# Embedding buffers, deviations and casts rearranged in the mixer of a quantized tower kernel

## What was changed

The second embedding buffer is a parity of `emb3`: rows are gathered straight into it, and only the repeated first sequence is copied. The two deviations of the front come from one `pow` over two values per row (`var + eps` and `(1 + eps) var + eps^2`, formed on VectorE). The product y = scan x tanh moves from GpSimd to VectorE. The casts of A (`lhs`) and of y to bf16 move from VectorE to GpSimd. ScalarE takes the covariance right behind the second gates, and TensorE does the quadratic form before y. In the front, the scaled and swapped tiles now come before the projections. In the prologue the constants are waited for in three groups, and VectorE normalizes the first weight unit before them; the biases are worked out later. The diff is cut: renamed arguments, semaphores and the moved transposes' helpers are left out.

```diff
-        emb_next = sb("emb_next", [P, KT, 2, EMB])
-        emb3 = sb("emb3", [P, KT, 3, EMB])
+        emb3 = sb("emb3", [P, 2, KT, 3, EMB])
...
-            sp.dma_start(wc[:, :, 0:GATES], w_in_v).then_inc(consts_in, 16)
-            sp.dma_start(wc[:, :, GATES:GATES + D], w_skip_v).then_inc(consts_in, 16)
-            sp.dma_start(gamma_sb[:], gamma).then_inc(consts_in, 16)
-            sp.dma_start(beta_sb[:], beta).then_inc(consts_in, 16)
+            sp.dma_start(gamma_sb[:], gamma).then_inc(wi_in, 16)
+            sp.dma_start(beta_sb[:], beta).then_inc(wi_in, 16)
+            sp.dma_start(wc[:, :, 0:GATES], w_in_v).then_inc(wi_in, 16)
+            sp.dma_start(wc[:, :, GATES:GATES + D], w_skip_v).then_inc(ws_in, 16)
...
-                    pool.indirect_dma_start(emb_next[:, k, e, :], None, table,
+                    pool.indirect_dma_start(emb3[:, par, k, e, :], None, table,
                                             bass.IndirectOffsetOnAxis(ap=idx_now[:, e * KT + k:e * KT + k + 1], axis=0)
                                             ).then_inc(emb_in, 16)
 
-            def take_embeddings(p):
+            def repeat_first(p, par):
 
                 pool.wait_ge(emb_in, p * 2 * KT * 16 + 2 * KT * 16)
-                pool.tensor_tensor(emb3[:, :, 0:2, :], emb_next[:], one[:].unsqueeze(2).unsqueeze(3).to_broadcast([P, KT, 2, EMB]),
-                                   ALU.mult).then_inc(next_copied, 1)
-                pool.tensor_tensor(emb3[:, :, 2, :], emb_next[:, :, 0, :], one[:].unsqueeze(2).to_broadcast([P, KT, EMB]),
+                pool.tensor_tensor(emb3[:, par, :, 2, :], emb3[:, par, :, 0, :], one[:].unsqueeze(2).to_broadcast([P, KT, EMB]),
                                    ALU.mult).then_inc(emb3_ready, 1)
 
-            def rsqrt_pair(p):
-
-                base = p * 6
-                pool.wait_ge(var1_ready, p + 1)
-                pool.tensor_tensor(stat[:, 0], var1[:], eps[:], ALU.add).then_inc(rsqrt_step, 1)
-                pool.wait_ge(rsqrt_step, base + 1)
-                pool.tensor_tensor(stat[:, 1], stat[:, 0], neg_half[:], ALU.pow).then_inc(rsqrt_step, 1)
-                pool.wait_ge(rsqrt_step, base + 2)
-                pool.tensor_tensor(stat[:, 2], var1[:], stat[:, 1], ALU.mult).then_inc(rsqrt_step, 1)
-                pool.wait_ge(rsqrt_step, base + 3)
-                pool.tensor_tensor(stat[:, 3], stat[:, 2], stat[:, 1], ALU.mult).then_inc(rsqrt_step, 1)
-                pool.wait_ge(rsqrt_step, base + 4)
-                pool.tensor_tensor(stat[:, 4], stat[:, 3], eps[:], ALU.add).then_inc(rsqrt_step, 1)
-                pool.wait_ge(rsqrt_step, base + 5)
-                pool.tensor_tensor(stat[:, 5], stat[:, 4], neg_half[:], ALU.pow).then_inc(rsqrt_step, 1)
-                pool.wait_ge(rsqrt_step, base + 6)
-                pool.tensor_tensor(stat[:, 6], stat[:, 5], stat[:, 1], ALU.mult).then_inc(r12_ready, 1)
-
-            def scale_embeddings(p):
-
-                for which, r in ((1, 1), (0, 6)):
-                    if r == 6:
-                        pool.wait_ge(r12_ready, p + 1)
-                    pool.tensor_tensor(scaled[:, which], emb3[:, :, 0:2, :], stat[:, r].unsqueeze(3).to_broadcast([P, KT, 2, EMB]),
-                                       ALU.mult).then_inc(scaled_ready, 1)
-
-            def multiply_y(p, e):
-                pool.wait_ge(scan_done, 2 * p + e + 1)
-                pool.wait_ge(tanh_ready, 2 * p + e + 1)
-                pool.tensor_tensor(gate_y[:, e, :], mix[:, e, 3, :], gate_y[:, e, :], ALU.mult).then_inc(y_ready, 1)
-
-            def low_lhs(p, e):
+            def scale_embeddings(p, par):
+
+                pool.wait_ge(var2_ready, p + 1)
+                pool.tensor_tensor(r12[:], var2[:], neg_half[:], ALU.pow).then_inc(r12_ready, 1)
+                pool.wait_ge(r12_ready, p + 1)
+                for which in (1, 0):
+                    pool.tensor_tensor(scaled[:, which], emb3[:, par, :, 0:2, :],
+                                       r12[:, 1 - which].unsqueeze(3).to_broadcast([P, KT, 2, EMB]), ALU.mult).then_inc(scaled_ready, 1)
+
+            def split_lhs(p, e):
+                pool.wait_ge(scaled_sb, p + 1)
+                pool.wait_ge(swap_sb, p + 1)
+                pool.wait_ge(stage_free[e], p + 1)
+                pool.tensor_tensor(idx_seen[:], neg_one[:, 0:1], neg_one[:, 0:1], ALU.mult)
+                pool.tensor_scalar(x_sb[:, e, 0, :], lhs[:, e, :], 1.0, None, ALU.mult).then_inc(lhs_hi, 1)
                 pool.wait_ge(lhs_hi, 2 * p + e + 1)
                 pool.tensor_tensor(x_sb[:, e, 1, :], lhs[:, e, :], x_sb[:, e, 0, :], ALU.subtract).then_inc(lhs_lo, 1)
 
-            def low_y(p, e):
+            def split_y(p, e):
+                pool.wait_ge(y_ready, 2 * p + e + 1)
+                pool.tensor_tensor(idx_seen[:], neg_one[:, 0:1], neg_one[:, 0:1], ALU.mult)
+                pool.tensor_scalar(x_sb[:, e, 2, :], gate_y[:, e, :], 1.0, None, ALU.mult).then_inc(y_hi, 1)
                 pool.wait_ge(y_hi, 2 * p + e + 1)
                 pool.tensor_tensor(x_sb[:, e, 3, :], gate_y[:, e, :], x_sb[:, e, 2, :], ALU.subtract).then_inc(y_lo, 1)
 
             pool.wait_ge(idx_in, 16)
-            gather(0, 0)
-            gather(0, 1)
-            take_embeddings(0)
-            pool.wait_ge(emb3_ready, 1)
-            gather(1, 0)
-            gather(1, 1)
-            rsqrt_pair(0)
-            scale_embeddings(0)
-            pool.wait_ge(swap_ps, 1)
-            pool.wait_ge(scaled_ready, 2)
-            take_embeddings(1)
+            gather(0, 0, 0)
+            gather(0, 1, 0)
+            repeat_first(0, 0)
+            gather(1, 0, 1)
+            gather(1, 1, 1)
+            scale_embeddings(0, 0)
+            repeat_first(1, 1)
 
             def mixer_step(p, u, h, front, more):
+                for e in range(2):
+                    split_lhs(p, e)
                 if h == 1:
                     pool_scale(pool, u)
-                for e in range(2):
-                    low_lhs(p, e)
-                for e in range(2):
-                    multiply_y(p, e)
-                for e in range(2):
-                    low_y(p, e)
+                if more:
+                    pool.wait_ge(swap_ps, p + 1)
+                    pool.wait_ge(proj_ps, p + 1)
+                    pool.wait_ge(scaled_ready, 2 * p + 2)
+                    gather(p + 2, 0, h)
+                    gather(p + 2, 1, h)
+                if front:
+                    scale_embeddings(p + 1, 1 - h)
+                for e in range(2):
+                    split_y(p, e)
                 if h == 1:
                     pool_multiply(pool, u)
                     pool_change(pool, u)
-                if more:
-                    pool.wait_ge(emb3_ready, p + 2)
-                    gather(p + 2, 0)
-                if front:
-                    rsqrt_pair(p + 1)
-                    scale_embeddings(p + 1)
-                if h == 1:
                     pool_weight(pool, u)
                     pool_bias(pool, u)
                 if more:
-                    gather(p + 2, 1)
-                    pool.wait_ge(swap_ps, p + 2)
-                    pool.wait_ge(scaled_ready, 2 * p + 4)
-                    take_embeddings(p + 2)
+                    repeat_first(p + 2, h)
...
-            pe.wait_ge(consts_in, 8 * 16)
             pe.wait_ge(pool_const, 2 + NS)
 
-            for j in range(3):
-                for k in range(KD):
-                    last = pe.matmul(bank[0][:, j:j + 1], wc[:, k, j * S:(j + 1) * S], beta_sb[:, k:k + 1],
-                                     start=(k == 0), stop=(k == KD - 1))
-            last.then_inc(cin_ps, 1)
+            def gate_offsets():
+                pe.wait_ge(wi_in, 3 * 16)
...
-            transpose_embeddings(0)
-            mean(0)
+            gate_offsets()
             pe.wait_ge(wg_ready, 1)
             weight_means(PROJ_BANK, 0, GATES)
+            transpose_embeddings(0, 0)
+            mean(0, 0)
             covariance(0)
+            quadratic(0)
+            pe.wait_ge(ws_in, 16)
             weight_means(SKIP_BANK, GATES, GATES + D)
-            pe.wait_ge(cin_ready, 1)
-            quadratic(0)
             pe.wait_ge(wc_ready, 1)
-            project()
+            project(0)
+            swap(0)
...
-                pe.wait_ge(front_ready, p + 1)
+                pe.wait_ge(swap_sb, p + 1)
                 if front:
-                    mean(p + 1)
+                    mean(p + 1, 1 - h)
+                pe.wait_ge(proj_sb, p + 1)
+                pe.wait_ge(scaled_sb, p + 1)
                 for e in range(2):
                     for j in range(3):
                         pe.matmul(bank[GATE_BANK[e][j]][:], gate_w[:, e, j * S:(j + 1) * S], gate_x[:],
                                   start=True, stop=True).then_inc(gates_ps, 1)
                 if front:
-                    transpose_embeddings(p + 1)
+                    transpose_embeddings(p + 1, 1 - h)
```

(199 more changed lines are left out.)

## What the kernel has to compute

```python
embs = weight[x]                                        # x (16, 512), weight (8000, 64)
h = einsum('bsd,btd->bst', embs, embs) / sqrt(64)       # (16, 512, 512)

# mixer on v = _layernorm(h)
u = layernorm(v, gamma, beta)
gates = u @ W_in + b_in                                 # 3 x 128 columns: delta, b_proj, c_proj
alpha = sigmoid(delta); tc = tanh(c_proj)
hs[t] = (1 - alpha[t]) * hs[t-1] + alpha[t] * b_proj[t] # scan over the tokens
h = h + (hs * tc) @ W_out + b_out + v @ W_skip + b_skip

# MLP on z = _layernorm(h); q() rounds blocks of 64 weights to 31 levels,
# with the best of 16 shrunken scales by squared error
h = h + relu(z @ q(w_fc).T) ** 2 @ q(w_proj).T          # hidden 2048
```

## Baseline

| | |
|---|---|
| time, median of 3 runs | 1762.79 us (1759.31 to 1764.26) |
| the profiled execution's own time | 1760.49 us |
| its span | 1758.6 us |
| busy: PE / DVE / ACT / POOL | 1523.8 / 1251.2 / 1033.8 / 818.4 us |
| chain that ended last, by engine | DVE 32%, PE 25%, issue 21%, ACT 11%, POOL 9% |

### Its profile

The page is one execution under the profiler, slowest core; times in us unless marked ns, Lnnn a source line. Parts: engine busy times, 40 slices in busy tenths (PEclk is TensorE's granted clock), DMA queues, the critical chain, the costliest instruction groups (busy, mean ns, idle before and its releaser), DMA issues.

```text
span 1758.6 us, 20467 instructions
## 1 busy us (share of the span) xinstructions
PE 1523.8 (87%) x6524; PEld 710.6 (40%) x6524; DVE 1251.2 (71%) x1707; ACT 1033.8 (59%) x1361; POOL 818.4 (47%) x598
## 2 busy tenths in 40 slices
PE   4676767867898998999898989989989899999998
PEld 3343434433343434444343434434434344444443
DVE  4996979789778787778787877887788762232322
ACT  1865666666766666666757576767575733333332
POOL 4566686754253535354544444454535352222222
PEclk9898989988899999999999999999999999999999
DMA  3023232221243434343434333434433334444342
GB/s 108 2 89 114 90 113 90 87 72 55 74 158 141 155 145 161 149 160 134 156 131 155 143 144 156 156 141 149 164 147 147 144 150 155 157 155 173 142 180 102
DMA packets 59104, 230.56 MB, mean 131 GB/s; under 512 B 6192, under 2 KB 23088, under 8 KB 43184
## 3 DMA queue, kind: packets, MB, share of 16 engines
q1 hardware_dynamic: 40688, 212.12, 31.7%
q10 hardware_dynamic: 16320, 15.73, 2.9%
q0 software_dynamic: 2048, 2.10, 0.6%
HBM read 135.43 MB, written 94.50 MB: 131 GB/s over the span
## 4 chain that ended last, share of the span: by engine, by line
DVE 32%; PE 25%; issue 21%; ACT 11%; POOL 9%; DVEq 1%; ACTq 1%; DMA 0%; SPq 0%; POOLq 0%
DVE q_dif L359 10%; DVE err L364 7%; ACT q_left L308 6%; PE bank L849 4%; PE bank L853 4%; PE bank L850 4%; DVE res L1276 3%; POOL g_lo L639 3%; ACT mix L1049 3%; PE bank L837 2%; PE bank L839 2%; PE bank L838 2%; DVE g_hi L1269 2%; POOL emb_next L540 2%; ACT q_dif L313 2%
## 5 line engine op out<-in xcount | busy, mean ns | idle before, releaser
L639 POOL TENSOR_TENSOR g_lo<-mix,g_hi 128x512 bf16<-128x512 f32 x256 | 414.1, 1617 | 763.6 <-DVE g_hi L1269 763.6
L313 ACT ACTIVATE q_dif<-q_dif,neg_top 128x1024 f32<-128x1024 f32 x256 | 294.0, 1148 | 302.7 <-DVE q_dif L359 296.1
L849 PE MATMUL bank<-pj_w,g_hi 128*128 128x512 bf16 x1024 | 392.3, 383 | 22.3 <-POOL g_lo L639 20.8
L850 PE MATMUL bank<-pj_w,g_hi 128*128 128x512 bf16 x1024 | 390.8, 382 | 0.0
L1269 DVE TENSOR_SCALAR g_hi<-mix 128x512 bf16<-128x512 f32 x256 | 126.1, 492 | 351.4 <-ACT mix L1049 349.9
L359 DVE SCALAR_TENSOR_TENSOR q_dif<-q_left,w_norm 128x1024 f32<-128x1024 uint8 x256 | 333.8, 1304 | 1.7
L1044 ACT ACTIVATE mix<-bank,c_bias 128x512 f32<-128x512 f32 x256 | 173.5, 678 | 270.0 <-PE bank L839 269.9
L364 DVE TENSOR_REDUCE err<-q_dif 128x16 f32<-128x1024 f32 x256 | 309.5, 1210 | 0.0
L308 ACT ACTIVATE q_left<-w_norm,q_max 128x1024 uint8<-128x1024 f32 x256 | 289.2, 1136 | 16.2 <-DVE w_norm L351 16.1
L853 PE MATMUL bank<-pj_w,g_lo 128*128 128x512 bf16 x1024 | 294.1, 379 | 0.0
L1276 DVE SCALAR_TENSOR_TENSOR res<-bank,res 128x512 f32<-128x512 f32 x256 | 174.0, 742 | 50.2 <-PE bank L853 50.2
(11 more groups left out here) (160 smaller groups left out, 1989.4 us busy)
## 6 DMA issues: line engine op xcount, KB each, us to landing
acc_dram<-res SPq DMA_DIRECT2D x62, 1026.0 KB, 5.2
res<-acc_dram SPq DMA_DIRECT2D x62, 1026.0 KB, 5.6
x_sb<-x_dram SPq DMA_DIRECT2D x62, 768.0 KB, 6.7
out<-res SPq DMA_DIRECT2D x16, 1024.0 KB, 4.3
x_dram<-x_sb SPq DMA_DIRECT2D x16, 768.0 KB, 4.1
w_next<-w_fc ACTq DMA_DIRECT2D x15, 256.0 KB, 3.7
w_next<-w_proj ACTq DMA_DIRECT2D x15, 256.0 KB, 4.2
w_raw<-w_fc ACTq DMA_DIRECT2D x15, 256.0 KB, 2.8
```

The costliest lines, as they stand in the source:

```text
L313: act.activation(q_dif[:, s % RING, :], q_dif[:, s % RING, :], ACT.Square, bias=neg_top[:, s:s + 1]).then_inc(q_sq_ready, 1)
L639: pool.tensor_tensor(g_lo[:, j % GR, :], act_g[:, j % GR, :], g_hi[:, j % GR, :], ALU.subtract).then_inc(g_lo_ready, 1)
L849: pe.matmul(bank[O_BANK + k][:], ghi, w_h, start=(c == 0), stop=False)
L850: pe.matmul(bank[O_BANK + k][:], ghi, w_l, start=False, stop=False)
```

## On the chip

Run time stayed within half a per cent, down by 0.23%.

The changed kernel takes 1757.43 us, median of 20 runs (1754.39 to 1760.56), against 1760.97 us of the kernel before, median of 20 runs, taken beside them. The ratio is 0.9977 with a 95% interval of 0.9971 to 0.9983: about 4 us faster, where 33 us were forecast.

The account below looks back on a forecast made before the run. VectorE's work was taken as the mixer's floor, with most waits above it GpSimd's. 25 us from three double turns plus 8 us from the prologue gave 33 us: 1762.8 - 33 = 1730 us, range 1712 to 1750.

Parts of the forecast that it names:

- The forecast 25 us: Mixer: 8.5 us saved in each of three double turns, 25 us, with the last one gaining little.
- The bound: Mixer: VectorE's work, 84 us in a typical 100, sets a floor, and the 16 us above it are waits.
- laid most of these waits to GpSimd: Mixer: most of the 16 us are GpSimd's; TensorE idles 6.06 and 10.03 us before two means for the embeddings' copy.
- should shrink from 56 us to about 48, since the next one can start right after the weights: Mixer, second step of a double turn: 56 us to about 48, the next starting after the weights at about 155.
- at most 1 us on a first step: Mixer, first step of a double turn: close to VectorE-bound, so it gains 1 us at most.
- they hardly would: Mixer: GpSimd puts four casts, eight gathers and the powers ahead of the y split, so the weights come hardly earlier.
- 8.5 us in each of three turns: Mixer: the gain per double turn from the shorter second step, 25 us over three.
- VectorE gives up four casts a step and takes two products and two tiny operations: about even: Mixer, VectorE's own work: casts given up and operations taken on roughly cancel, with no gain or loss counted.
- The weight update also no longer stands behind a gather and two powers of 1.68 us: Mixer, GpSimd's list: the weight update is freed of a gather and two 1.68 us powers; no separate gain given.
- The prologue, "8 us": Prologue: the first normalization, at 22.02 before, is taken at once and fills VectorE's empty time, gaining 8 us.
- The rival that the prediction named: Mixer and prologue: GpSimd's queue costs some 5 us in each of eight steps, prologue gains nothing, near 1775 us; slower 0.06.

## Looking back

### Why the prediction was wrong

**The main cause.** The change took away what TensorE waited for in the mixer, and TensorE does not set its pace. The engine with the least idle time there is VectorE. Its sum of work and waits over two double turns (four steps) hardly changed: 169.9 us of work and 28.9 of waits before, 175.2 and 21.6 after, 198.8 against 196.7 us. Its largest wait, for the MLP weights that GpSimd forms, stayed at 8.5 us a turn (8.8 before); with only those weights moved up in GpSimd's list, it fell to 3.0 us and the kernel to 1747.53 us. The forecast 25 us there did not come; the 4 us of the result are what the prologue wins, less what the mixer's steps lose. With the prologue of before put back in, the changed mixer took 1765.21 us, 0.31% (0.20 to 0.42) more than the kernel before. The time after, 1757.43 us, lies 7 us above the upper end of the forecast range, 1750 us.

**The bound was named rightly and then left aside.** The prediction began with VectorE, busy for 84 us in 100 with 16 us of waits above it, and then laid most of these waits to GpSimd, by TensorE's idle time (6.06 and 10.03 us before the means of two steps). Those are waits of another engine. VectorE's own, in a turn of the kernel before, read by groups of lines (busy time, mean ns | idle before, and its releaser):

```profile
L400 DVE TENSOR_TENSOR fc_w<-bank,fc_w 128x512 f32 x1 | 0.7, 691 | 8.8 <-ACT fc_w L328 8.8
L1215 DVE TENSOR_SCALAR mix<-mix 128x512 f32<-128x512 f32 x4 | 1.7, 425 | 3.2 <-ACT mix L992 3.2
```

While TensorE waited for the embeddings, VectorE had trial quantizations to work on. What a late start of the step can have cost it is the 3.2 us before the gates' first operation, and in the turn before this one another 2.5 us for the mean. Both did go to 0.0 after. The 8.8 us for the weights are the larger part, and they stayed, at 8.5 us.

**The step that failed: the second step of a double turn "should shrink from 56 us to about 48, since the next one can start right after the weights".** It did not shrink. From one step's mean on TensorE to the next, the second steps took 55.9, 54.4 and 55.6 us before, and 56.2, 56.2 and 56.0 after; the first steps went from 44.0 and 44.6 to 42.1 and 42.2. (The prediction had put at most 1 us on a first step.) The middle one of the second steps after begins with this row and ends with the mean at 250.09:

```profile
193.86 1.16 PE L677 MATMUL bank<-emb,ones_mean 128*128 128x128 f32 x8
```

TensorE does start 4 us behind the weights instead of 12. But the step ends sooner only if the weights come sooner, and the prediction itself said that they hardly would. 8.5 us in each of three turns were put down for a wait that VectorE did not have. That the weights' place in GpSimd's list was what held VectorE is shown by a run: with the weights formed ahead of the y split, nothing else changed, VectorE's wait fell from 8.5 to 3.0 us and the kernel to 1747.53 us, 9 us less than the change, although TensorE waited 6.6 us a turn for embeddings again.

Why the weights did not come sooner stands in GpSimd's list. The last three operations on them are L416, L421 and L426 (before: L413, L418 and L423). In the kernel before, two of the three had been done ahead of the powers that give the deviations, and only the last was left behind them:

```profile
131.16 1.90 POOL L413 TENSOR_TENSOR w_clip<-w_scaled,qs 128x1024 f32<-128x1024 f32 x1
...
149.25 2.34 POOL L423 TENSOR_TENSOR w_q<-w_raw,w_clip 128x1024 f32<-128x1024 f32 x1
```

After, the y split and all three stand behind the power: from its start to the end of the weights it is 19.2 us (226.71 to 245.86) instead of 9.1 (142.48 to 151.59). The power itself starts 10 us earlier in the turn, 21.2 us ahead of VectorE's operation on the weights instead of 11.2; the 10.1 us more of work behind it use that up.

**"VectorE gives up four casts a step and takes two products and two tiny operations: about even".** It was not even. Its work in two turns rose from 169.9 to 175.2 us, in the second of the two from 85.9 to 87.5. By groups of lines in that turn, before and then after:

```profile
L1149 DVE TENSOR_SCALAR x_sb<-lhs 128x512 bf16<-128x512 f32 x4 | 2.5, 625 | 0.0
L1153 DVE TENSOR_SCALAR x_sb<-gate_y 128x512 bf16<-128x512 f32 x4 | 1.5, 419 | 0.0
L1171 DVE TENSOR_SCALAR var<-mean_var 128x4 f32<-128x4 f32 x4 | 0.8, 191 | 0.1
L351 DVE TENSOR_TENSOR w_norm<-w_norm,qs 128x1024 f32<-128x1024 f32 x1 | 1.3, 1300 | 0.0
```

```profile
L1158 DVE TENSOR_TENSOR gate_y<-mix,gate_y 128x512 f32<-128x512 f32 x4 | 2.8, 691 | 0.1
L1176 DVE TENSOR_SCALAR var<-mean_var 128x4 f32<-128x4 f32 x4 | 2.5, 614 | 0.1
L354 DVE TENSOR_TENSOR w_norm<-w_norm,qs 128x1024 f32<-128x1024 f32 x1 | 1.9, 1878 | 0.0
```

The casts saved 4.0 us, the product costs 2.8 and the two tiny operations 0.6. But unchanged operations grew: the one on 128x4 values took 614 ns on average instead of 191, the product of the normalization 1878 ns instead of 1300, together 2.3 us. They overlap with GpSimd's subtractions, which the kernel before has too, but which now fall beside other operations of VectorE:

```profile
192.08 1.16 POOL L575 TENSOR_TENSOR x_sb<-gate_y,x_sb 128x512 bf16<-128x512 f32 x1
...
200.36 1.16 POOL L568 TENSOR_TENSOR x_sb<-lhs,x_sb 128x512 bf16<-128x512 f32 x1
```

```profile
192.20 1.06 DVE L1176 TENSOR_SCALAR var<-mean_var 128x4 f32<-128x4 f32 x1
...
200.71 1.88 DVE L354 TENSOR_TENSOR w_norm<-w_norm,qs 128x1024 f32<-128x1024 f32 x1
...
228.32 0.17 DVE L1176 TENSOR_SCALAR var<-mean_var 128x4 f32<-128x4 f32 x1
```

The small operation ends at 193.26, when GpSimd's subtraction ends (193.24). At 228.32, beside GpSimd's power (226.71 to 229.65), the same operation takes 0.17 us, so not every operation of GpSimd holds it up. The Trainium skill's page "SBUF — State Buffer", section "Who interferes with whom", says that VectorE and GpSimd share one pair of ports as an exclusive lock, that a `tensor_scalar` can be of the kind that takes it, and that whoever issues first then has it for the whole instruction. The two rows at 192 us agree with it. The one at 228.32, with the power in progress, shows no hold-up; there the measurement decides.

**What the casts cost.** GpSimd's groups in the same turn of the trace after:

```profile
L566 POOL TENSOR_SCALAR x_sb<-lhs 128x512 bf16<-128x512 f32 x5 | 7.9, 1579 | 0.0
L573 POOL TENSOR_SCALAR x_sb<-gate_y 128x512 bf16<-128x512 f32 x4 | 6.0, 1494 | 0.0
L555 POOL TENSOR_TENSOR r<-var,neg_half 128x16 f32<-128x16 f32 x2 | 5.9, 2946 | 13.1 <-DVE var L1147 13.1
```

One of the five casts of `lhs` belongs to the neighbouring turn. A cast that takes VectorE 0.42 us takes GpSimd 1.49 us, and the two of y stand right ahead of the weights. With the casts put back on VectorE, the kernel took 1749.27 us (0.9938 of the time before), 7 us less than the change; VectorE's wait for the weights fell from 8.5 to 3.8 us. So this part of the change was a loss, which the prediction had named as a delay and priced at nothing. The Trainium skill's page "Perfetto Trace Analysis", section "Optimizing Scalar/DVE Operations", warns that moving operations between VectorE and GpSimd might not help, since they share a read port. The run agrees that it did not help. What it shows as the cost is the casts' own length ahead of the weights: of a hold-up of VectorE by them it shows next to nothing, as VectorE's work rose by 2.9 us a turn when it took back casts of 3.2 us.

**"The weight update also no longer stands behind a gather and two powers of 1.68 us"** was half right. The gathers are out of the way: GpSimd is through with them at 223.4 and then waits 3.30 us for the variance. But the single power over twice the values takes 2.94 us where two took 1.68 and 1.64. Up to the scaling, GpSimd needs 3.0 us (226.71 to 229.73) instead of 4.8 (142.48 to 147.29), and the power still precedes the weights.

**The prologue, "8 us", was right in size.** Put back to one wait for all constants, with the orders of the loads and engines of before, it made the changed kernel 9.5 us slower (1.0031 against 0.9977 of the time before). The run undid all of this at once, so what the early normalization alone gives is not shown.

**The rival that the prediction named** let GpSimd's longer list cost 5 us in each of eight steps and the prologue gain nothing, at 1775 us. In the mixer its direction was right and its size was not, and in the prologue it was wrong: with the prologue of before, the changed mixer gave up 5.5 us, and 3 to 4 us of it were lost before VectorE took the weights of the first double turn. Between the end of the first normalization and that of the second, VectorE worked 77.9 us against 77.5 and lay idle 2.9 us longer (9.8 against 6.9). Of these, 1.95 us are its wait for the first mean: the change put the centring of the embeddings at the head of the step, and VectorE comes to it before TensorE has the mean. No run took the rest apart. Nor did any put the y product, the two embedding buffers or the joined power back alone, so what each of them is worth is not shown.

### What to carry to other kernels

Price a removed wait on the engine that sets the length of the stage: list that engine's own waits, with what ended each, and count only those that the change shortens. In a list that each engine works off in order, ask what still stands ahead of the result that the bound engine waits for; moving that result up gave 9 us here, which two embedding buffers and earlier gathers had not. An operation moved from VectorE to GpSimd costs there its length on GpSimd (1.49 us instead of 0.42), and if it stands ahead of a result that VectorE waits for, it lengthens that wait (with the casts on GpSimd 8.5 us a turn, without them 3.8). Look also at what a rearrangement puts beside what: GpSimd's subtractions made operations of VectorE longer that they had not met before.

### What the runs showed of the hardware

GpSimd's power grows with the number of elements: 1.68 us for 128x8 values, 2.94 us for 128x16. A VectorE operation on 128x4 values takes 0.17 us, or 1.06 us when it starts beside a GpSimd subtraction of 1.16 us, but 0.17 us beside GpSimd's power. The issue of a gather takes GpSimd 0.94 us in the prologue before, where VectorE is idle, and 1.42 us on average over the sixteen of the turn above, where VectorE is at work. That VectorE works is not enough to make it longer: in the mixer before, one took 0.94 us (at 100.90, beside VectorE's reductions) and another 1.65 us (at 137.37). What makes the difference was not tried. The group of the turn after:

```profile
L542 POOL DMA_INDIRECT emb<-table,idx_now x16 | 22.7, 1417 | 4.6 <-issue 4.6
```
